# Two small matrix products of the group norm, and three small VectorE steps, change places in a fused norm-and-attention kernel

## The edit

Only the order of steps changes. On TensorE the product for the variances (G 1) moves from behind S and P of slot 1 to the end of slot 0, behind the k projection; the product for the means (G 0) moves from behind P of slot 8 to behind the fifth q projection (Q 4). On VectorE the step that reads the variances goes ahead of the row maximum of slot 1, the diagonal (E) ahead of the low part of the output (P 11), and the copy of the means behind the softmax steps of slot 8. In the turn of PSUM banks the means and Q 4 change places.

```diff
 PE_ORDER = (
-    each("S", 0, 0) + each("P", 1, 10) + each("Z", 2, 5) + each("V", 0, 0) + each("K", 0, 1)
-    + each("S", 0, 1) + each("P", 1, 11) + each("G", -1, 1) + each("V", 0, 1) + each("G", -1, 2) + each("Y", 1, 0)
+    each("S", 0, 0) + each("P", 1, 10) + each("Z", 2, 5) + each("V", 0, 0) + each("K", 0, 1) + each("G", -1, 1)
+    + each("S", 0, 1) + each("P", 1, 11) + each("V", 0, 1) + each("G", -1, 2) + each("Y", 1, 0)
...
-    + each("S", 0, 8) + each("P", 0, 6) + each("G", -2, 0) + each("Q", -1, 4, 5)
+    + each("S", 0, 8) + each("P", 0, 6) + each("Q", -1, 4) + each("G", -2, 0) + each("Q", -1, 5)
...
 DVE_ORDER = (
-    each("S", 0, 0) + each("D", -1, 1) + soft(0) + each("Z", 2, 4) + each("V", 0, 0) + each("Z", 2, 5)
-    + each("S", 0, 1) + each("G", -1, 1) + each("K", 0, 1) + each("P", 1, 11) + each("E", -1, 0) + soft(1)
+    each("S", 0, 0) + each("D", -1, 1) + soft(0) + each("Z", 2, 4) + each("V", 0, 0) + each("Z", 2, 5) + each("G", -1, 1)
+    + each("S", 0, 1) + each("K", 0, 1) + each("E", -1, 0) + each("P", 1, 11) + soft(1)
...
-    + each("S", 0, 8) + each("Q", -1, 3) + each("G", -2, 0) + soft(8) + each("Q", -1, 4) + each("B", -2, 0)
+    + each("S", 0, 8) + each("Q", -1, 3) + soft(8) + each("G", -2, 0) + each("Q", -1, 4) + each("B", -2, 0)
```

## The computation

```python
# x: (64, 14, 14, 768), 12 heads of 64; G = 32 groups of 24 channels
g = x.reshape(B, H, W, 32, 24)
m = mean(g, axis=(1, 2, 4));  s = var(g, axis=(1, 2, 4))
n = ((g - m) / sqrt(s + 1e-5)).reshape(x.shape)
qkv = n @ qkv_w.T + qkv_b          # q and v also get n @ la.T @ lb.T
attn = (q * hd**-0.5) @ k.T + rel_h[..., None] + rel_w[..., None, :]
out = softmax(attn) @ v
return x + out @ proj_w.T + proj_b
```

## The kernel as it stood

| | |
|---|---|
| median of three runs | 3287.11 us (3285.56 to 3288.53) |
| profiled execution | 3287.48 us, span 3285.6 us |
| TensorE matmul busy | 3200.6 us, 97% of the span |
| VectorE busy | 2749.9 us, 84% |
| ScalarE busy | 2125.3 us, 65% |
| mean granted TensorE clock | 0.986 of full speed |

### Profiler output for the unedited kernel

One profiled execution on the slowest core, in us unless ns is written; L12 is line 12 of the kernel. 1 busy time (PEld: TensorE's weight loads), 2 busy tenths in 40 slices (PEclk: granted clock), 3 DMA queues, 4 the chain that ended last, 5 costly groups with the idle time before them and its releaser, 6 DMA issues.

```text
span 3285.6 us, 78572 instructions
## 1 busy us (share of the span) xinstructions
PE 3200.6 (97%) x31280; PEld 1995.8 (61%) x31280; DVE 2749.9 (84%) x5490; ACT 2125.3 (65%) x5491; POOL 35.2 (1%) x65
## 2 busy tenths in 40 slices
PE   6789999999999999999999999999999999999999
PEld 3456666666666666666666666666666666666665
DVE  8688888888888888888888888888888888888875
ACT  2566666666666666666666666666666666666664
POOL 1000000000000000000000000000000000000000
PEclk6899999999999999999999999999999999999999
DMA  4156776666766666676656776666776666676656
GB/s 148 43 106 127 147 142 122 119 124 131 144 142 124 121 123 131 140 142 127 121 125 128 142 142 130 121 118 133 138 145 131 118 120 133 134 145 137 116 108 126
DMA packets 1265503, 420.09 MB, mean 128 GB/s; under 512 B 1092754, under 2 KB 1245026, under 8 KB 1265138
## 3 DMA queue, kind: packets, MB, share of 16 engines
q1 hardware_dynamic: 1248898, 376.49, 59.9%
q10 hardware_dynamic: 16240, 38.58, 4.0%
HBM read 86.60 MB, written 38.54 MB: 38 GB/s over the span
## 4 chain that ended last, share of the span: by engine, by line
PE 66%; DVE 21%; ACT 7%; issue 2%; DMA 0%; SPq 0%
PE ring L735 35%; PE ring L802 14%; PE score L778 6%; DVE split L995 5%; PE o_ps L792 5%; ACT prob L886 5%; DVE sums L1021 3%; PE ring L757 3%; DVE row_max L973 3%; PE ring L826 2%; DVE split L987 1%; DVE rel_sb L966 1%; DVE k_lo L940 1%; DVE v_split L948 1%; DVE x_sb L1045 1%
## 5 line engine op out<-in xcount | busy, mean ns | idle before, releaser
L735 PE MATMUL ring<-xn,w_hi 128*128 128x392 f16 x6912 | 1712.5, 329 | 4.5 <-PEq L284 4.2
L735 PE MATMUL ring<-xn,w_lo 128*128 128x392 f16 x3456 | 1133.3, 328 | 0.0
L886 ACT ACTIVATE prob<-score,neg_max,exp_scale 98x196 f32<-98x196 f32 x1536 | 769.8, 510 | 306.0 <-DVE neg_max L977 302.8
L735 PEld LDWEIGHTS ring<-xn,w_hi 128*128 128x128 f16 x6912 | 643.0, 96 | 474.1 <-issue 10.0
L995 DVE SCALAR_TENSOR_TENSOR split<-prob,row_inv,split 98x196 f16<-98x196 f32 x1536 | 545.7, 418 | 9.0
L973 DVE TENSOR_REDUCE row_max<-score 98x4 f32<-98x784 f32 x384 | 372.2, 969 | 167.5 <-PE score L778 167.4
L735 PEld LDWEIGHTS ring<-xn,w_lo 128*128 128x128 f16 x3456 | 331.7, 96 | 243.8 <-issue 2.5
L802 PE MATMUL ring<-o_hi,w_hi 128*128 128x392 f16 x1116 | 368.0, 330 | 0.0
L802 PE MATMUL ring<-o_hi,w_lo 128*128 128x392 f16 x1116 | 367.1, 329 | 0.0
L802 PE MATMUL ring<-o_lo,w_hi 128*128 128x392 f16 x1116 | 367.1, 329 | 0.0
L896 ACT ACTIVATE split<-prob,row_inv 98x196 f16<-98x196 f32 x768 | 310.7, 455 | 72.6 <-DVE row_inv L981 71.8
(11 more groups left out here) (152 smaller groups left out, 4531.3 us busy)
## 6 DMA issues: line engine op xcount, KB each, us to landing
x_sb<-in_x ACTq DMA_DIRECT2D x32, 1176.0 KB
y_sb<-in_x SPq DMA_DIRECT2D x186, 196.0 KB
out<-y_sb SPq DMA_DIRECT2D x186, 196.0 KB
rel_q<-rel_sb SPq DMA_DIRECT2D x128, 122.5 KB, 2.3
stage<-in_L_conv_qkv_w SPq DMA_DIRECT2D x3, 2304.0 KB, 19.0
turned<-split SPq DMA_TRANSPOSE x384, 4.2
rel_q<-rel_sb SPq DMA_DIRECT2D x128, 24.5 KB, 2.2
v_tok<-v_split SPq DMA_TRANSPOSE x192, 3.7
```

Of the source, the lines that this page charges most:

```text
L735: last = T.matmul(ring[:, bank, 0:NT], w[:, c, 128 * j:128 * j + 128], xn[:, par, xx, :, c, 0:HALF], start=(c == 0 and part == 0), stop=(c ...
L886: last = A.activation(prob[:, head, half, :], score[0:HALF, head, TOK * half:TOK * half + TOK], ACT.Exp, bias=neg_max[:, k % 2, i:i + 1], ...
```

## On the chip

The kernel needs nearly the same time, 0.26% less.

| | before | after |
|---|---|---|
| median | 3287.47 us (10 runs) | 3278.53 us (10 runs) |
| ratio | | 0.9974, 95% interval 0.9966 to 0.9983 |
| profiled execution | 3287.48, span 3285.6 us | 3279.18, span 3277.3 us |
| TensorE matmul busy | 97% | 98% |

The change takes 8.9 us by the medians, 0.26%; the interval of the ratio is 5.6 to 11.2 us. The time lies in the range that was given (3276.0 to 3287.5), 3 us under the predicted 3281.5.

What follows compares the result with a forecast made beforehand. TensorE, busy 97% of the span with short waits, was taken to set the pace. Diagonal -6.9, means -4, variance +4.3 gave -6.6, less about 1 for o_lo: -5.6 us, 3281.5, range 3276.0 to 3287.5.

Steps and rivals of the forecast that it cites:

- What bounds it: Where the change acts, TensorE sets the pace, busy 97% of the span against VectorE's 84%, and its waits are short.
- The diagonal's waits: TensorE's product of the diagonal waits for VectorE in 19 pairs, 0.36 us each; all 6.9 us were to go.
- The variance's product behind a projection: The variances' product, 0.06 us behind a p-v product, was estimated at 0.2 behind a projection: 4.3 us come back.
- a new wait for o_lo: o_lo comes about 0.15 us later in slot 1; about 1 us was allowed for pairs where it becomes late.
- The means: Moving the means' product was to remove its 5.2 us wait and most of the single 2.8: net about -4 us.
- The product between two projections: The means' product in its new place was estimated at 0.42 us in all, against about 0.49 in the old.
- The first pair's single wait of 2.8 us: One lone wait of the means' product for VectorE's second sum; most of its 2.8 us was to go.
- The way to the other side: Slower, 3294 us, if the variance's product cost 0.42 us (+11 us) and o_lo took over 6.9 us; slower given 0.06.

## Afterwards

### Why the prediction was right, and which of its terms missed

The main cause: the change takes away short waits of TensorE for VectorE, and TensorE is the engine that sets the end. The kernel went from 3287.5 to 3278.5 us, 8.9 us less, about 3.4 of them from the variance and the diagonal and about 5.9 from the means, each half measured alone (3283.96 and 3281.50 us against 3287.38; intervals 1.0 to 6.6 and 3.0 to 8.5 us). By place (a slot is one of the twelve stretches of a pair, each opened by a score product), from the traces over 30 pairs: slot 1 gives 9.5 us, slot 8 gives 8.1, slot 0 takes 5.2, slot 9 takes 5.7, slot 10 takes 1.4, within its scatter, and the first pair gives about 3.9; together 9.2.

**What bounds it: right.** TensorE was called the pace-setter with short waits. The pieces of 0.15 to 0.4 us that were taken from its chain, or put into it, were found again in the lengths of the slots.

**The diagonal's waits, said to go entirely (-6.9 us): right, and a little more came.** The wait is gone from all pairs. Slot 1 fell by 0.32 us on average, 9.5 us in 30 pairs; 1.8 of these are the variance's product that moved out (30 x 0.06) and 7.7 the waits. In the kernel before, a pair with a full wait of 0.39 us took 8.41 us for the slot and one without 7.98: 0.43 us, about 0.04 more than is listed. The 0.36 us that the list of waits gives are the mean of the 19, shorter ones among them. The argument given for it, that the diagonal only had to come ahead of o_lo, was too short. With just these two steps exchanged the kernel took 3286.4 us against 3287.4, within the uncertainty: the wait for the diagonal vanished, and TensorE waited for o_lo instead, 3.2 us in all, so that slot 1 was only 0.05 us shorter on average. In the changed kernel the variance is formed earlier as well, and there neither wait is left. VectorE reads it ahead of the row maximum, and GpSimd's power is done 1.0 us before VectorE starts the diagonal (1614.16 and 1615.13 us in one pair), where with the exchange alone it ended 0.04 us before (1720.00 and 1720.04); and TensorE's product at the end of slot 0 gives VectorE 0.2 us more before slot 1's results are due. How much each of the two counts was not measured.

**The variance's product behind a projection, estimated at 0.2 us (+4.3 us back): right.** It takes 0.21 us in the chain, and the slot's median went from 7.98 to 8.18 us. The estimate had no measured case behind it, only 0.06 and 0.31 us on either side, so that it hit so closely is in part luck.

**About 1 us for a new wait for o_lo: did not come.** The changed kernel has no wait for it in the middle pairs. The fear was sound, though, as the kernel with the exchanged steps shows.

**The means, forecast at -4 us: the step that missed.** Measured alone it was -5.9 us (interval 3.0 to 8.5), of three parts, of which none has the forecast size:

- The product between two projections was priced like the diagonal's, 0.31 us and 3.09 for the projection behind it. It costs 0.15 us, and the projection behind it stays at 2.99. So slot 8 lost 0.27 us and not 0.07: -8.1 us in 30 pairs, where the forecast had about 2.1. By the slot's length the product and its wait cost 0.27 + 0.15 = 0.42 us in the old place, not 0.49. The Trainium skill's page "TensorEngine Tiling (Array Packing)", section Tiling Modes, says that changing the tiling mode drains TensorE. The trace agrees in direction: the means' product contracts 98 rows between neighbours of 128 and costs 0.15 us; the diagonal's contracts 64 rows between such neighbours, and costs 0.31 and 0.10 in what follows. No run here changed the mode alone.
- Slot 9 grew by 0.19 us, +5.7 us, which nothing in the prediction foresaw. VectorE's copy of the means used to lie in a wait for ScalarE's exponentials (0.97 us of idle time right behind it) and now lies behind the softmax, in a stretch where VectorE is busy; and TensorE's slot 8 is 0.27 us shorter. VectorE's last q step then comes just as TensorE needs it; how much of this is the copy's and how much the shorter slot 8's was not measured. With the 1.7 us centring step put behind that q step the slot was back at 9.16 us and the kernel took 3272.6 us, 5.9 us under the changed one. That slots 8 and 9 together still give about the forecast's 2.1 us, 8.1 - 5.7 = 2.4, is luck: two errors of some 6 us cancelled.
- The first pair's single wait of 2.8 us was to go for the most part, about 2 us. By the means of three profiles each, the stretch from the first q projection to the first score product is 3.9 us shorter with the product in its new place. The wait itself was 2.8, 2.0 and 2.1 us in the three profiles with the old place, 2.3 on average, so some 1.6 us of the 3.9 are something else. Before, the fifth and sixth q projections stood behind the wait, and every bias step behind it. TensorE's granted clock also differs there: over the 9 us from 116 us it was 0.81 before, between the 2.4 GHz level (1.0) and the 1.2 GHz level (0.5), and 1.00 after. TensorE had stood still for 2.8 us ahead of that, but the clock fell at various places of the first 250 us in all six profiles, and with only the two steps exchanged, where TensorE had stood still for 2.1 us, it did not fall there (1.00) and the stretch still took 41.2 us, against 41.3 with only the variance and the diagonal moved, where it was 0.81. How much of the 1.6 us is the clock stays open.

**The way to the other side, 3294 us**, needed the variance's product to cost 0.42 us and o_lo to take over all the waits. The first was measured at 0.21; the second happened only with the two steps exchanged alone.

In sum the forecast of -5.6 us was 3.3 us short. The means account for about 2 of it, the new wait that did not come for 1, and the higher cost of the diagonal's waits for 0.8; these add to 3.7, which agrees with 3.3 within the scatter of the runs.

### What to carry to other kernels

When an engine that sets the pace waits a little for a neighbour once per round, move the waiting product to where its input has long been ready, and price the new place by its own neighbours and by the product's own shape: here the same product cost 0.06 us in one place and 0.21 in another, and of two small products that both stand between projections one cost 0.15 us and the other, of another shape, 0.31. Look at the step that moves on the helping engine as well: a copy that lay in idle time cost nothing that shows; with the same copy in a busy stretch, and TensorE's slot ahead 0.27 us shorter, the next slot took 5.7 us more in 30 rounds, where the whole change gave 8.9. Where two results of one engine are both nearly late, exchanging them only moves the wait from the one to the other (3286.4 against 3287.4 us); start the chain that feeds them earlier.

### What was unexpected of the hardware

A result that comes just in time is not free. In slot 9 of the changed kernel the list of TensorE's matmul waits shows nothing for the middle pairs and the chain 0.03 us, and still the slot is 0.19 us longer. The small product in front of the bias step, 0.16 us, was hidden behind the projection when the last VectorE step that it waits for began 1.0 us ahead of the product (before) or 1.8 us ahead (centring later), and stands in the open when it begins 0.77 us ahead (changed). The Trainium skill's page "TensorE: Matmul & The Clock Gate", section Part 2: What happens when you issue a matmul, has the drain of one matmul overlap the fill of the next, and a single one pay for it; the 0.16 us that appear here, and are 0.00 in the chain with the input early, agree with that. No run here separates such a drain from the weight load that came late as well.

The list of waits of the weight loads does show it, and says too much: 14.8 us in 31 pairs, 0.40 us in each middle pair, against 2.8 us in the first pair alone with the centring step moved. The cost, 0.19 us, lies between the two lists. The distance from slot to slot is the better measure.
